# Attention output: halves aligned by a DMA, added by GpSimd and folded by 64-row transposes one unit later

### Which function is being tuned?

```python
x = group_norm(x)                     # (4, 512, 64, 32), 32 groups
xn = layernorm(transpose(x, (0, 2, 3, 1)), gamma1, beta1)
q, k, v = split(xn @ w_qkv + b_qkv, 3)          # w_qkv: 512 x 1536
attn = softmax(q @ k.T * 64 ** -0.5)            # per head: 2048 x 2048
o = layernorm(attn @ v, gamma2, beta2) @ w_out + b_out
out = x_in + transpose(o + xn, back)
```

### What was edited?

ot's lower 64 partitions are brought by a DMA to ot_low in partitions 0 to 63. GpSimd adds them to ot[0:64]. The fold is then four transposes of 64 rows each instead of four products with `fold`; the four products of acc with ones stay. It comes one unit later (TAKE is the old place, where ScalarE still copies ot, FOLD the new) and stands ahead of the products with v in that unit. VectorE takes the folded block ahead of its second sum, and the layout of the folded block in the bank is 256 columns of output followed by 4 denominators.

```diff
--- before.py
+++ after.py
@@ -58,7 +58,8 @@
           {24 + 2 * t: t for t in range(NT)}]
 LOAD_QK, LOAD_V = 16, 16
 NM_TURN = {UPB * n + AHEAD: n + 1 for n in range(NT)}
-FOLD = {UPB * n + LAG: n - 1 for n in range(NT)}
+TAKE = {UPB * n + LAG: n - 1 for n in range(NT)}
+FOLD = {UPB * n + LAG + 1: n - 1 for n in range(NT)}
 
 
 LOAD_OB, LOAD_Z = 5, 14
@@ -178,6 +179,7 @@
         b_qk = sb("b_qk", [P, 1])
         b_v = sb("b_v", [P, 1])
         ot = sb("ot", [P, W])
+        ot_low = sb("ot_low", [DH, W])
         rs = sb("rs", [P, 2, W])
         o_st = sb("o_st", [P, 2, 4, DH])
         nm4 = sb("nm4", [P, 2, 4, NT])
@@ -185,7 +187,6 @@
         rden = sb("rden", [P, 4])
         carrier = sb("carrier", [P, 1])
         ident = sb("ident", [P, P])
-        fold = sb("fold", [P, DH])
         ones = sb("ones", [P, 1])
         zero = sb("zero", [P, 1])
         avg_c = sb("avg_c", [P, P])
@@ -214,7 +215,7 @@
         ps = ctx.enter_context(nc.psum_tensor("ps", [P, 8, W], F32))
 
 
-        const_set, const_ready, fold_ready, par_in = sem("const_set"), sem("const_ready"), sem("fold_ready"), sem("par_in")
+        const_set, const_ready, par_in = sem("const_set"), sem("const_ready"), sem("par_in")
         bias_ready = sem("bias_ready")
         sq_half, sq_sum = sem("sq_half"), sem("sq_sum")
 
@@ -240,7 +241,7 @@
         s_ready, e_ready, ph_ready, pl_ready = sem("s_ready"), sem("e_ready"), sem("ph_ready"), sem("pl_ready")
         acc_step, acc_ready, pv_done = sem("acc_step"), sem("acc_ready"), sem("pv_done")
 
-        fold_full = sem("fold_full")
+        fold_full, low_in, both_ready = sem("fold_full"), sem("low_in"), sem("both_ready")
         ot_ready, rden_ready, o_ready, o_out = sem("ot_ready"), sem("rden_ready"), sem("o_ready"), [sem("o_out0"), sem("o_out1")]
 
         ob_in = [sem(f"ob_in{t}") for t in range(NT)]
@@ -349,11 +350,18 @@
                     sp.dma_start(wo_dram[half, :, k, :], tile[:, 3 * C:4 * C]).then_inc(w_out, 16)
             sp.wait_ge(w_out, 64 * NK)
 
+            def bring_low(slot, q):
+
+                sp.wait_ge(ot_ready, slot.h * NT + (q + 1))
+                sp.dma_start(ot_low[:, :], ot[DH:P, :]).then_inc(low_in, 16)
+
             def beside(b, p, slot, u):
                 s, b_h = slot.odd, p * 2 + slot.odd
+                if u in TAKE and not (slot.first and TAKE[u] < 0):
+                    bring_low(slot, TAKE[u])
                 if not slot.has_next:
                     beside_last(b, slot, u)
-                if u in FOLD and not (slot.first and u == LAG) and (slot.has_next or FOLD[u] < 0):
+                if u in FOLD and not (slot.first and FOLD[u] < 0) and (slot.has_next or FOLD[u] < 0):
                     q = FOLD[u]
                     store_heads(b, b_h + (-1 if q < 0 else 0), slot.h + (-1 if q < 0 else 0), q % NT)
                 if u == LOAD_QK and slot.has_pair:
@@ -390,6 +398,7 @@
                         beside(b, p if i < 2 * UNITS - OPEN else p + 1, slot, u)
                 for slot, u in turn(b, HEADS // 2 - 1, last_pair=True):
                     beside(b, HEADS // 2 - 1, slot, u)
+                bring_low(Slot(b + 1, 0, 0), -1)
 
                 if not final:
                     sp.wait_ge(pv_done, b * (HEADS * UNITS) + HEADS * UNITS)
@@ -430,8 +439,15 @@
             nc.gpsimd.affine_select(out=groups, in_=groups, compare_op=ALU.is_ge, fill=0.0, base=GROUP - 1,
                                     pattern=[[GROUP, P // GROUP], [0, GROUP]], channel_multiplier=-1).then_inc(const_ready, 1)
 
+            def add_halves(slot, q):
+
+                pool.wait_ge(low_in, slot.h * (16 * NT) + 16 * (q + 1))
+                nc.gpsimd.tensor_tensor(ot[0:DH, :], ot[0:DH, :], ot_low[:, :], ALU.add).then_inc(both_ready, 1)
+
             def unit(slot, u):
 
+                if u in TAKE and not (slot.first and TAKE[u] < 0):
+                    add_halves(slot, TAKE[u])
                 pool.wait_ge(ph_ready, slot.units + (u + 1))
                 pool.wait_ge(pv_done, slot.two_before(u))
                 nc.gpsimd.tensor_tensor(pl[:, u % 2, :], probs[:, u % 2, :], ph[:, u % 2, :], ALU.subtract).then_inc(pl_ready, 1)
@@ -477,6 +493,7 @@
                         unit(slot, u)
                 for slot, u in turn(b, HEADS // 2 - 1, last_pair=True):
                     unit(slot, u)
+                add_halves(Slot(b + 1, 0, 0), -1)
                 if not final:
 
                     for t in range(3):
@@ -526,8 +543,8 @@
             def unit(slot, u):
                 s = slot.odd
 
-                if u in FOLD and not (slot.first and u == LAG):
-                    take_output(slot, FOLD[u])
+                if u in TAKE and not (slot.first and TAKE[u] < 0):
+                    take_output(slot, TAKE[u])
                 t = ended(QK_PROJ, u)
                 if t is not None and slot.has_next:
                     qk_halves_staged(slot, t)
@@ -713,13 +730,13 @@
 
 
                 dve.wait_ge(fold_full, h * NT + (q + 1))
-                src = ps[:, bank, 0:4 * (DH + 1)].rearrange("p (t c) -> p t c", c=DH + 1)
-                nc.vector.reciprocal(rden[:, :], src[:, :, DH]).then_inc(rden_ready, 1)
+                src = ps[:, bank, 0:4 * DH].rearrange("p (t c) -> p t c", c=DH)
+                nc.vector.reciprocal(rden[:, :], ps[:, bank, 4 * DH:4 * DH + 4]).then_inc(rden_ready, 1)
                 dve.wait_ge(rden_ready, h * NT + (q + 1))
                 if not direct:
                     dve.wait_ge(o_out[q % 2], stores + 16 * (q // 2))
                 dest = ob[:, q * 4:(q + 1) * 4, C - DH:C] if direct else o_st[:, q % 2, :, :]
-                nc.vector.tensor_tensor(dest, src[:, :, 0:DH],
+                nc.vector.tensor_tensor(dest, src,
                                         rden[:, :].rearrange("p (t o) -> p t o", o=1).to_broadcast([P, 4, DH]),
                                         ALU.mult).then_inc(o_ready, 1)
 
@@ -816,24 +833,23 @@
                 if u - 1 in V_TURN[slot.odd] and slot.has_next:
                     v_remainders(slot.h + 1, 1 - s, V_TURN[slot.odd][u - 1])
                 steps = max_steps(slot, u)
-                folds = u in FOLD and not (slot.first and u == LAG)
+                folds = u in FOLD and not (slot.first and FOLD[u] < 0)
                 for i in range(2):
                     if i == 0 or not folds:
                         sum_block(slot, u, i)
                     if i == 0 and folds:
-                        sum_block(slot, u, 1)
                         q = FOLD[u]
                         if q < 0:
                             take_fold(slot.h - 1, NT - 1, slot.stores - 16 * NT // 2)
                         else:
                             take_fold(slot.h, q, slot.stores, direct=not slot.has_next)
+                        sum_block(slot, u, 1)
                     if steps:
                         ahead, q, step = steps[i]
                         reduce_max(slot.h + ahead, q, step, slot.mx, slot.mx_half, 2 * u + i)
 
             dve.wait_ge(par_in, 80)
             dve.wait_ge(const_ready, 1)
-            nc.vector.tensor_tensor(fold[:, :], ident[:, 0:DH], ident[:, DH:P], ALU.add).then_inc(fold_ready, 1)
             nc.vector.tensor_tensor(bias_y[:, :], par[:, 1, :], par[:, 4, :], ALU.add).then_inc(bias_ready, 1)
             dve.wait_ge(bias_ready, 1)
 
@@ -1002,13 +1018,12 @@
 
 
 
-                pe.wait_ge(ot_ready, slot.h * NT + (q + 1))
+                pe.wait_ge(both_ready, slot.h * NT + (q + 1))
                 pe.wait_ge(acc_ready, slot.units + (q + 1) * UPB)
                 for i in range(4):
-                    o, w = i * (DH + 1), slice(i * P, (i + 1) * P)
-                    nc.tensor.matmul(ps[:, bank, o:o + DH], ot[:, w], fold[:, :], start=True, stop=True)
-                    last = nc.tensor.matmul(ps[:, bank, o + DH:o + DH + 1], acc[:, q % 2, w], ones[:, :],
-                                            start=True, stop=True)
+                    w = slice(i * P, (i + 1) * P)
+                    nc.tensor.matmul(ps[:, bank, 4 * DH + i:4 * DH + i + 1], acc[:, q % 2, w], ones[:, :], start=True, stop=True)
+                    last = nc.tensor.transpose(ps[:, bank, i * DH:(i + 1) * DH], ot[0:DH, w], ident[0:DH, 0:DH])
                 last.then_inc(fold_full, 1)
 
             def probs_times_v(slot, u):
@@ -1048,11 +1063,11 @@
             def unit(slot, u):
                 s = slot.odd
                 scores(slot, u)
-                if u >= LAG or not slot.first:
-                    probs_times_v(slot, u - LAG)
                 if folds(slot, u):
                     pe.wait_ge(mx_free[0], slot.mx_half + steps_before(slot, u))
                     fold_output(slot, FOLD[u])
+                if u >= LAG or not slot.first:
+                    probs_times_v(slot, u - LAG)
                 if u in QK_PROJ and slot.has_next:
                     t, part, parts = QK_PROJ[u]
                     if u == 0:
@@ -1091,7 +1106,7 @@
 
```

(3 more changed lines are left out.)

### Where does the old version spend its time?

How to read it: one execution, slowest core, us unless ns; L and a number is a source line. 1 busy time by engine, 2 the same in 40 slices (tenths; PEclk the granted TensorE clock), 3 DMA queues, 4 the chain that set the end, 5 groups by cost and what they waited for, 6 DMA issues and landing times. The chain is left out here.

```text
span 3876.6 us, 62339 instructions
## 1 busy us (share of the span) xinstructions
PE 3635.1 (94%) x16432; PEld 2880.3 (74%) x16432; DVE 3223.5 (83%) x5438; ACT 2593.5 (67%) x3802; POOL 2665.0 (69%) x1104
## 2 busy tenths in 40 slices
PE   3999999998899999999889999999988999999988
PEld 1788888876578788887657888887765888888866
DVE  6888888887888888888778888888877888888884
ACT  2577777776367777777636777777753777777773
POOL 5677777785367777777446777777735777777772
PEclk8999999998899999999889999999988999999998
DMA  5221222221422221222142222221223222222122
GB/s 217 63 44 41 50 43 43 44 73 66 132 61 45 49 44 41 43 42 79 68 129 47 45 50 45 50 45 39 74 86 105 48 44 50 44 50 43 39 74 76
DMA packets 326332, 239.48 MB, mean 62 GB/s; under 512 B 225616, under 2 KB 250192, under 8 KB 322896
## 3 DMA queue, kind: packets, MB, share of 16 engines
q1 hardware_dynamic: 325968, 235.29, 23.8%
HBM read 86.02 MB, written 56.62 MB: 37 GB/s over the span
## 5 line engine op out<-in xcount | busy, mean ns | idle before, releaser
L437 POOL TENSOR_TENSOR pl<-probs,ph 128x1024 fp32r<-128x1024 f32 x1024 | 2449.5, 2402 | 864.5 <-ACT ph L548 858.2
L686 DVE TENSOR_REDUCE nm<-ps 128x1 f32<-128x512 f32 x2048 | 1387.8, 684 | 331.1 <-PE ps L997 326.8
L544 ACT ACTIVATE probs<-ps 128x512 f32<-128x512 f32 x2048 | 1109.4, 593 | 408.5 <-PE ps L1046 387.1
L548 ACT ACTIVATE ph<-probs 128x1024 fp32r<-128x1024 f32 x1024 | 1085.9, 1060 | 308.4 <-PE ps L1027 302.1
L1026 PE MATMUL ps<-ph,v_hl 128*128 128x512 f32 x2048 | 826.4, 404 | 39.7 <-ACT ot L524 24.2
L1045 PE MATMUL ps<-q_hh,k_hl 128*128 128x512 f32 x2048 | 815.8, 398 | 4.6 <-ACT probs L544 4.4
L1027 PE MATMUL ps<-pl,v_hl 128*128 128x512 f32 x2048 | 811.6, 396 | 0.0
L1046 PE MATMUL ps<-q_lm,k_h 128*128 128x512 f32 x2048 | 811.4, 396 | 0.0
L997 PE MATMUL ps<-k_hl,q_hh 128*128 128x512 f32 x2048 | 700.5, 416 | 51.7 <-DVE nm L686 27.6
L704 DVE TENSOR_TENSOR ps<-ps,probs 128x512 f32<-128x512 f32 x896 | 619.9, 692 | 34.7 <-ACT probs L544 31.7
L708 DVE TENSOR_TENSOR ps<-ps,probs 128x512 f32<-128x512 f32 x896 | 619.5, 691 | 8.6 <-DVE ps L704 0.5
(11 more groups left out here) (102 smaller groups left out, 2733.4 us busy)
## 6 DMA issues: line engine op xcount, KB each, us to landing
q_hh<-rs SPq DMA_DIRECT2D x224, 128.0 KB, 2.4
k_hl<-rs SPq DMA_DIRECT2D x224, 128.0 KB, 2.4
xb<-in_x_dram SPq DMA_DIRECT2D x16, 1024.0 KB, 8.3
w_halves<-w_scratch SPq DMA_DIRECT2D x128, 128.0 KB, 2.6
z_scratch<-xb SPq DMA_DIRECT2D x16, 1024.0 KB, 4.5
vt<-z_scratch SPq DMA_DIRECT2D x64, 256.0 KB, 3.0
out_dram<-vt SPq DMA_DIRECT2D x64, 256.0 KB, 3.2
k_h<-rs SPq DMA_DIRECT2D x112, 128.0 KB, 2.4
```

What stands on the lines that cost most here:

```text
L437: nc.gpsimd.tensor_tensor(pl[:, u % 2, :], probs[:, u % 2, :], ph[:, u % 2, :], ALU.subtract).then_inc(pl_ready, 1)
L544: e = nc.scalar.activation(probs[:, u % 2, i * W:(i + 1) * W], ps[:, BANK_S[(2 * u + i + 64 * s) % 3], :], ACT.Exp, scale=SCALE).then_inc( ...
L548: nc.scalar.activation(ph[:, u % 2, :], probs[:, u % 2, :], ACT.Copy).then_inc(ph_ready, 1)
L686: nc.vector.tensor_reduce(nm4[:, q % 2, i, kc:kc + 1], ps[:, BANK_MX[n % 2], :], op=ALU.max, axis=AX.X, negate=True).then_inc(mx_free[n % ...
```

### What were the times without the change?

| | before |
|---|---|
| time, median of 3 | 3877.78 us (3872.85 to 3881.66) |
| profiled execution, its own time | 3878.4 us |
| its span | 3876.6 us |
| TensorE busy (matmul) | 3635.1 us, 94% |
| VectorE busy | 3223.5 us, 83% |
| ScalarE busy | 2593.5 us, 67% |
| GpSimd busy | 2665.0 us, 69% |
| mean granted clock | 0.967 |

### What was expected?

The prediction took TensorE to set the pace inside the 1,024 attention units, its products following almost without gaps. Its terms: 3878 - 45 (fold) - 18 (maxima waits) + 25 (tie) + 5 (batch ends) = 3845 us, range 3795 to 3895.

### What happened to the run time?

Change in run time: +5.7%.

| | before | after |
|---|---|---|
| time, median | 3876.04 us (4 runs) | 4096.08 us (4086.49 to 4104.94, 4 runs) |
| ratio, 95% interval | | 1.0566 [1.0532, 1.0599] |
| span of the profiled execution | 3876.6 us | 4101.7 us |
| mean granted clock | 0.967 | 0.935 |
| TensorE busy, instructions | 3635.1 us, 16432 | 3785.8 us, 15920 |

The changed kernel is slower by 5.7%, 220 us. TensorE issues 512 instructions less and is busy 151 us longer. The page of the changed kernel shows it: first the engines and the clock by slices (PEclk in tenths; each digit covers a fortieth of the span), then groups as in the earlier trace rows, and the new transfer.

The account below looks back on a forecast made before the run.

Parts of the forecast that it names:

- Four transposes make the fold shorter, 1.35 for 1.70 us (-45 us): In 128 folds on TensorE: four transposes at 0.11 to 0.15 us replace eight instructions, saving 0.35 us per fold, 45 us.
- The products for the maxima no longer wait for the folded output (-18 us): On TensorE behind the fold: products with v come between, so most of 20 us of waits (13.9 and 5.9) goes.
- The sum is ready in a tie with TensorE, 0.2 us per fold (25 us): At each moved fold: GpSimd's add done at 1505.7, when TensorE arrives; 0.2 us charged per fold, 25 us in all.
- The batch ends cost about 5 us: At the four batch ends only one output projection covers the chain of copy, transfer and add: about 5 us in all.
- GpSimd has room, so the add is free: GpSimd gets 154 us more, about 1.2 us per add, but idles 864.5 us in front of its usual subtraction.
- The strongest way to the other side: Late GpSimd add or slower transfer: TensorE waits 1 us per fold, 128 us against 63 saved, about 3938 us; slower 0.21.

### Why was the prediction wrong?

It said 3845 us, range 3795 to 3895, and faster with a chance of 0.70; the change took 4096.08 us for 3876.04, 5.7% longer.

The main cause is the chain copy, DMA, GpSimd add, which arrives late: TensorE waited 91 us at its folds, 53 of the 128 with a wait over 0.15 us, where before it waited at none, and its clock fell far more often: 58 stretches at half clock beside folds for 8, which is all of the clock lost more. The mean granted clock went from 0.967 to 0.935, 139 us of lost clock more. With transfer and add left out and all else as changed, the kernel took 3866 us, 230 us less. With both kept but TensorE no longer waiting for the sum it took 3908 us, so 188 us hang on that wait and 42 us on the work of transfer and add.

- **Four transposes make the fold shorter, 1.35 for 1.70 us (-45 us): wrong.** The fold took 1.96 us without a wait and 2.03 us in the changed kernel. A quarter went from 0.25 (the fold's two instructions) + 0.20 us (the two on the sums) to 0.20 (transpose) + 0.31 (the two on the sums behind it), so both terms were too low: a transpose was priced at 0.11 to 0.15 us, and the eight instructions on the sums at 0.85 us. The price came from a group's busy time over its count, 77.6 us over 512 transposes, which includes the tail of each group of four that runs on beneath the next products; and those came four in a row, 0.35 us for all four by their starts. It does not carry to transposes that alternate with fp32 products. Alone, in the moved place, they cost 18 us (3866 against 3848 us); alone in the old place, with the order in a quarter turned too, they cost 67 us (3946 us for 3879), with a clock of 0.958. Why the products behind a transpose start later was not separated.
- **The products for the maxima no longer wait for the folded output (-18 us): right in direction.** Their waits for it are gone. The move alone, with the old products in the new order and no chain, took 3848 us, 30 us less than before.
- **The sum is ready in a tie with TensorE, 0.2 us per fold (25 us): wrong.** The parts were well sized (landing 2.2 us after the issue for 2.4, add 1.30 us for 1.2), and where the previous unit has a projection the folds hardly waited, 3.4 us over 76 of them. (In the sum behind the tie, a copy done at 1501.94 and 2.4 us to land give 1504.3, not 1504.5; the tie does not hang on it.) But the reading was of one fold whose previous unit has a projection. Others have none (units of about 2.3 us by the starts of the kernel before): there TensorE waited 0.6 us in steady heads and up to 5.7 us at the end of a batch. In unit 18 of the even heads the transfer was queued on SyncE behind the nine DMAs of the next weights and biases: 2.3 to 4.3 us of wait. Moving those loads behind it took 28 us of these waits away and about 30 us of time, by medians of runs that spread over 20 us. At the end of a batch the transfer landed behind the loads of the other heads' outputs, up to 6.9 us after its issue.
- **The batch ends cost about 5 us: wrong.** Only the very last fold of each batch was meant, and these four waited 2 us in all. But the five folds ahead of it, where TensorE has no projections left to compute, waited 40 us.
- **The clock had no term at all: the largest miss.** A wait of 4.6 us was followed by at least 7.4 us at 1.2 GHz, and 139 us more of clock were lost over the span. The same chain lost 63 us of clock with the old products in the fold (3994 against 3848 us in time) and 171 us with the transposes (4096 against 3866 us). So late chain and transposes make each other worse: 146 + 18 = 164 us as single costs on top of the moved fold, 248 us together.
- **GpSimd has room, so the add is free: nearly.** The 166 us of adds cost 42 us together with the transfer, as GpSimd stands waiting for a late transfer with pl's subtraction behind it; the products with v waited 31 us longer for pl.
- **The strongest way to the other side** named the late transfer and a 1 us wait at every fold, 3938 us. The mechanism was the true one, with a mean of 0.7 us, but the price left the clock out. (Its sum is also 5 us off: 3878 + 128 - 63 is 3943.)

Left open: what in the transposing fold brings the clock down. The runs show that it fell with transposes in the old place without a wait (0.958), and not in the moved place (0.975 against 0.971 with products). With the late chain it fell even beside 16 folds that waited 0.11 us at most; with the chain and the old products it fell beside no such fold, and with the transposes in the moved place but no chain beside no fold at all. So in this place the chain and the transposes lower the clock together where neither does alone; why is not shown. All four products first and then all four transposes were not tried.

### What carries over to other kernels?

A new link through DMA and another engine has to be early at its worst place, not at the one fold that was read: list the shortest units ahead of the consumer and what else the issuing queue and the DMA engines have then. Where TensorE runs at full clock without gaps, a wait of a few microseconds is to be priced with the stretch at 1.2 GHz behind it; here the clock lost (139 us) was more than the waits (91 us). Price small TensorE instructions by the distance of starts in the same surroundings, not by a group's busy time over its count.

### What did the runs show of the hardware?

- Transposes of 128 columns in a row start 0.09 us apart; a 64-row transpose between pairs of fp32 products takes 0.20 us and the pair of instructions behind it 0.31 us instead of 0.20.
- TensorE idle for 4.6 us: the granted clock fell to 0.50 and stayed there for at least 7.4 us of running products. A wait of 2.92 us, which ended at 1215.36 in the changed kernel, was followed by half clock from 1216.4 to 1223.3 as well.
- A 128 KB transfer within the core's memory landed 2.2 us after its issue (median), and up to 6.9 us while the DMA engines were full. Its add on GpSimd, 64x512, took 1.30 us, against 2.40 us for 128x1024.
